# A selective scan with its channels regrouped: four states times 32 channels in each tile

**Trace summary.** One profiled execution on the slowest core, in us unless ns is written; L12 is line 12 of the kernel. 1 busy time (PEld: TensorE's weight loads), 2 busy tenths in 40 slices (PEclk: granted clock), 3 DMA queues, 4 the chain that ended last, 5 costly groups with the idle time before them and its releaser, 6 DMA issues.

```text
span 20376.4 us, 209709 instructions
## 1 busy us (share of the span) xinstructions
PE 17017.8 (84%) x52352; PEld 7152.1 (35%) x52352; DVE 16607.2 (82%) x15366; ACT 11673.1 (57%) x18543; POOL 12740.7 (63%) x5892
## 2 busy tenths in 40 slices
PE   8788888888888888888888888888888888777766
PEld 5333333333333333333333333333333333222222
DVE  0788878888788887888878887888878888899974
ACT  1566656666566665666556665666656666566641
POOL 0566656666566665666666666666666666677740
PEclk8899989999899998999989998999989999899975
DMA  3100010000100001000010001000010000000025
GB/s 114 35 30 30 30 29 30 30 30 30 29 30 30 30 30 29 30 30 30 23 36 30 30 30 29 30 30 30 30 29 30 30 30 27 7 5 5 5 86 198
DMA packets 368334, 717.96 MB, mean 35 GB/s; under 512 B 82829, under 2 KB 83827, under 8 KB 350596
## 3 DMA queue, kind: packets, MB, share of 16 engines
q1 hardware_dynamic: 358852, 647.88, 9.6%
q10 hardware_dynamic: 9216, 67.11, 0.8%
HBM read 562.82 MB, written 152.12 MB: 35 GB/s over the span
## 4 chain that ended last, share of the span: by engine, by line
PE 51%; DVE 20%; issue 20%; ACT 4%; DMA 3%; POOL 1%; DVEq 1%; SPq 0%; ACTq 0%; POOLq 0%
PE banks L441 19%; DVE banks L910 11%; PE banks L354 11%; DVE h_mem L918 5%; PE banks L419 4%; PE banks L427 4%; DMA windows_mem<-g_scr 3%; PE banks L432 2%; PE banks L448 2%; PE banks L413 2%; DVE yt L927 2%; PE banks L349 1%; PE banks L367 1%; PE banks L365 1%; ACT sp_e L647 1%
## 5 line engine op out<-in xcount | busy, mean ns | idle before, releaser
L1046 POOL TENSOR_TENSOR weighted<-h_mem,c_sb 128x1024 f32<-128x1024 f32 x4096 | 9687.5, 2369 | 5927.0 <-PE banks L441 2978.4
L918 DVE TENSOR_TENSOR_SCAN h_mem<-decay_mem,h_mem,banks 128x512 f32<-128x512 f32 x8192 | 10042.3, 1267 | 145.9
L441 PE MATMUL banks<-weighted,ident 128*128 128x512 f32 x16384 | 8248.9, 628 | 218.6 <-DVE yt L927 171.0
L910 DVE TENSOR_TENSOR banks<-u,banks 128x1024 f32<-128x1024 f32 x4096 | 4978.3, 1215 | 1205.6 <-PE banks L427 1156.4
L670 ACT ACTIVATE decay_mem<-dt,A 128x512 f32<-128x512 f32 x8192 | 5402.0, 714 | 58.2 <-POOL dt L1070 58.2
L677 ACT ACTIVATE c_sb<-banks 128x512 f32<-128x512 f32 x4096 | 2437.8, 595 | 5147.0 <-PE banks L432 5133.1
L441 PEld LDWEIGHTS banks<-weighted,ident 128*128 128x128 f32 x16384 | 3255.0, 200 | 3082.2 <-issue 2230.5
L427 PE MATMUL banks<-parts,onehot 96*128 96x512 bf16 x4096 | 1656.9, 405 | 1569.5 <-DVE h_mem L918 1531.2
L354 PE MATMUL banks<-windows_mem,w_taps 128*32 128x512 f32 (+3 forms) x12288 | 2315.0, 577 | 0.0
L427 PEld LDWEIGHTS banks<-parts,onehot 96*128 96x128 bf16 x4096 | 416.7, 102 | 4034.6 <-DVE h_mem L918 2931.8
L419 PE MATMUL banks<-dbl,dt_w 8*128 8x512 f32 x1024 | 890.4, 964 | 933.0 <-DVE parts L896 570.8
(11 more groups left out here) (121 smaller groups left out, 13576.0 us busy)
## 6 DMA issues: line engine op xcount, KB each, us to landing
windows_mem<-in_x SPq DMA_DIRECT2D x256, 1792.0 KB, 7.1
xr_scr<-xr SPq DMA_DIRECT2D x256, 256.0 KB, 2.0
h_mem<-xr_scr SPq DMA_DIRECT2D x64, 1024.0 KB
out<-h_mem ACTq DMA_DIRECT2D x64, 1024.0 KB, 9.4
g_in<-g_tok SPq DMA_DIRECT2D x256, 59.5 KB, 2.6
g_tok<-q_feat SPq DMA_DIRECT2D x8, 1088.0 KB
g_scr<-g SPq DMA_DIRECT2D x256, 34.0 KB
decay_mem<-g_scr SPq DMA_DIRECT2D x32, 136.0 KB
```

The lines of the kernel that those rows point to most:

```text
L441: last = nc.tensor.matmul(y_ps[h], ident[:, :], weighted[:, n % WRING, h, :], start=n == 0, stop=n == S - 1)
L910: nc.vector.tensor_tensor(unit_ps[n % 2], u[:, par, :, :], b_ps[n % 2][:, None, :].broadcast_to([128, HALVES, CH]), ALU.mult) \
L918: nc.vector.tensor_tensor_scan(h[:, n, half, :], decay[:, n % DRING, half, :], unit_ps[n % 2][:, half, :], h[:, n, half, CH - 1:CH], ALU.m ...
L1046: nc.gpsimd.tensor_tensor(weighted[:, n % WRING, :, :], h[:, n, :, :], c_sb[:, n % CRING, None, :].broadcast_to([128, HALVES, CH]), ALU.mu ...
```

**Timings so far.**

| what | us |
|---|---|
| median of 3 runs | 20399.04 |
| the profiled execution's own time | 20378.2 |
| its span in the trace | 20376.4 |
| busy in the span: TensorE / VectorE / GpSimd / ScalarE | 17017.8 / 16607.2 / 12740.7 / 11673.1 |
| VectorE busy from 10000 to 12000 us (TensorE) | 1687.37 (1707.82) of 2000 |
| VectorE busy from 17600 to 19200 us, in the last image (TensorE) | 1460.94 (1205.53) of 1600 |
| VectorE, 8000 to 10000 us: waits for key sums (L831), residues (L891) | 80.2 in 27 times, 52.3 in 28 |

**Task.**

```python
dbl = xm @ x_proj_w.T
dtr, Bm, Cm = jnp.split(dbl, [DT_RANK, DT_RANK + D_STATE], axis=-1)
dt = jax.nn.softplus(dtr @ dt_proj_w.T + dt_proj_b)
A = -jnp.exp(A_log)
dA = jnp.exp(dt[..., None] * A)[0]
dBx = (dt[..., None] * Bm[:, :, None, :] * xm[..., None])[0]
def step(h, inp):
    dA_t, dBx_t, C_t = inp
    h = dA_t * h + dBx_t
    return (h, h @ C_t)
_, ys = jax.lax.scan(step, h0, (dA, dBx, Cm[0]))
y = (ys[None] + Dp * xm) * jax.nn.silu(z)
```

**Patch.** A unit is now four states (one group) times 32 partitions each; a partition holds two neighbouring channels side by side. A chunk still has 16 units: 4 groups of states times 4 sets of 64 channels. dt and u are stored to DRAM for each chunk and read back four times, each row onto four partitions. B and C are spread once for a group of states. The sums over states use a 64-column matrix, two units side by side in the columns. The states live in a ring of four tiles, the product in one PSUM buffer where there were two, and several steps of the next chunk's preparation stand one to three units earlier.

```diff
+GS = 4
+GROUPS = S // GS
+PAIRS = DI // 64
+            def store_dt(f):
+                sync.wait_ge(s["dt_ready"], after(f))
+                sync.dma_start(dt_scr.rearrange("(h p) t -> p h t", h=HALVES), dt[:, :, :]).then_inc(dt_stored, 16)
+                sync.wait_ge(dt_stored, f * 16 + 32)
+                sync.sem_inc(dt_kept, 1)
...
+            def pair_rows(scr, p):
+                at = scr[64 * p:64 * p + 1, :]
+                return bass.AP(at.tensor, at.offset, [[0, GS], [2 * CH, 32], [1, 2 * CH]])
+            def spread_dt(f, p):
+                sync.wait_ge(s["decay_ready"], after(f * S - PAIRS + p))
+                sync.dma_start(dt4[:, p, :, :].rearrange("c i t -> c (i t)"), pair_rows(dt_scr, p)).then_inc(dt_spread[p], 16)
+            def spread_u(f, p):
+                sync.wait_ge(s["mixed"], after(f * S - PAIRS + p))
+                sync.dma_start(u4[:, p, :, :].rearrange("c i t -> c (i t)"), pair_rows(u_scr, p)).then_inc(u_spread[p], 16)
...
+                    if ahead:
+                        store_dt(f)
+                        spread_dt(f, 0)
+                        store_u(f)
+                        spread_dt(f, 1)
+                        spread_dt(f, 2)
+                        spread_u(f, 0)
+                        spread_dt(f, 3)
+                        spread_u(f, 1)
                     if layer0 and not last:
                         window(img + 1, local + 2, j, q + IMG_CH + 2)
+                    if ahead:
+                        spread_u(f, 2)
+                        spread_u(f, 3)
...
-            def sum_unit(q, n):
-                pe.wait_ge(s["multiplied"], after(q * S + n))
-                if n == 0:
+            def sum_units(q, m):
+                g, h = m // 2, m % 2
+                pe.wait_ge(s["multiplied"], after(q * S + 2 * m + 1))
+                if m == 0:
                     pe.wait_ge(s["y_taken"], after(q * 2 - 1))
-                for h in range(HALVES):
-                    last = nc.tensor.matmul(y_ps[h], ident[:, :], weighted[:, n % WRING, h, :],
-                                            start=n == 0, stop=n == S - 1)
+                for i in range(2):
+                    for k in range(2):
+                        last = nc.tensor.matmul(y_ps[h][64 * k:64 * k + 64, :], pick[:, i, :],
+                                                weighted[:, (2 * m + k) % WRING, i, :], start=g == 0 and i == 0,
+                                                stop=g == GROUPS - 1 and i == 1)
...
-            def mix(q, n, par):
-                if n == 0:
-                    dve.wait_ge(s["u_ready"], after(q))
-                dve.wait_ge(s["scanned"], after((q * S + n) * 2 - 2))
-                dve.wait_ge(s["b_done"], after(q * S + n))
-                nc.vector.tensor_tensor(unit_ps[n % 2], u[:, par, :, :],
-                                        b_ps[n % 2][:, None, :].broadcast_to([128, HALVES, CH]), ALU.mult) \
-                    .then_inc(s["mixed"], 1)
+            def mix(q, n):
+                g, p = n // PAIRS, n % PAIRS
+                if g == 0:
+                    dve.wait_ge(u_spread[p], q * 16 + 32)
+                if p == 0:
+                    dve.wait_ge(s["b_done"], after(q * GROUPS + g))
+                dve.wait_ge(s["scanned"], after((q * S + n) * 2 - 1))
+                nc.vector.tensor_tensor(unit_ps, u4[:, p, :, :], bc_ps[g % 2][:, None, :].broadcast_to([128, 2, CH]),
+                                        ALU.mult).then_inc(s["mixed"], 1)
...
             def gate(q, par):
-                dve.wait_ge(s["summed"], after(q * S + (S - 1)))
+                dve.wait_ge(s["summed"], after(q * (S // 2) + S // 2 - 1))
...
-                        if n == 5 and ahead:
+                        if n == 3 and ahead:
                             residues(f, 1 - par)
-                        if n == 6 and ahead:
+                        if n == 4 and ahead:
                             last_parts(f, 1 - par)
...
-                        if n == 11 and ahead:
+                        if n == 8 and ahead:
                             softplus_max(f)
```

More of the change, by code:

```diff
@@ L26 @@
 DRING = 4
-CRING = 4
-WRING = 2
+WRING = 4
+GS = 4
+GROUPS = S // GS
+PAIRS = DI // 64
+HCOLS = 2 * CH + GROUPS - 2
 BN_EPS, NORM_EPS = 1e-5, 1e-6
@@ L38 @@
 CREDIT = 80
-TAPS_AT = {9: (0, 5), 10: (5, 10), 11: (10, 15), 12: (15, 20), 13: (20, 25)}
-DECAYS_AT = {s: (s + 3,) for s in range(13)} | {13: (), 14: (16,), 15: (17, 18)}
+TAPS_AT = {8: (0, 5), 9: (5, 10), 10: (10, 15), 11: (15, 20), 12: (20, 25)}
 def after(item):
@@ L100, in program, with states @@
         zeros = sb("zeros", [1, EDGE * F])
[L101 to L105, removed]
+        h_mem = sb("h_mem", [128, WRING * 2 * HCOLS])
+        h_ring = h_mem[:, :].rearrange("c (k i t) -> c k i t", k=WRING, i=2)
+        decay_mem = sb("decay_mem", [128, DRING * 2 * CH])
+        decay = decay_mem[:, :].rearrange("c (k i t) -> c k i t", k=DRING, i=2)
+        weighted = sb("weighted", [128, WRING, 2, CH])
+        spread_mem = sb("spread_mem", [128, 2 * PAIRS * 2 * CH])
+        spread = spread_mem[:, :].rearrange("c (a p i t) -> c a p i t", a=2, p=PAIRS, i=2)
+        dt4, u4 = spread[:, 0, :, :, :], spread[:, 1, :, :, :]
+        def states(par, n):
+            first = GROUPS - 1 - n // PAIRS + (CH - 1 if par else 0)
+            return h_ring[:, n % WRING, :, first:first + CH]
         y_relu = sb("y_relu", [128, CH])
@@ L139, in program @@
         mom = sb("mom", [128, 4])
-        fin_x = [h_mem[:, k * FIN:(k + 1) * FIN] for k in range(FIN_BUFS)]
-        fin_y = [h_mem[:, k * FIN:(k + 1) * FIN] for k in (FIN_BUFS, FIN_BUFS + 1)]
+        fin_x = [spread_mem[:, k * FIN:(k + 1) * FIN] for k in range(FIN_BUFS)]
+        fin_y = [h_mem[:, k * FIN:(k + 1) * FIN] for k in range(2)]
         fin_g = [decay_mem[0:F, 0:FIN], decay_mem[0:F, FIN:2 * FIN],
@@ L170, in program @@
         xr_stored, image_stored, mv_loaded = sem("xr_stored"), sem("image_stored"), sem("mv_loaded")
+        dt_stored, u_stored = sem("dt_stored"), sem("u_stored")
+        dt_kept, u_kept = sem("dt_kept"), sem("u_kept")
+        dt_spread = [sem(f"dt_spread{p}") for p in range(PAIRS)]
+        u_spread = [sem(f"u_spread{p}") for p in range(PAIRS)]
         fin_loaded = [sem(f"fin_loaded{p}") for p in range(FIN_BUFS)]
@@ L198, in _ @@
         def _(sync):
-            for x in (*feat_stored, xr_stored, image_stored, *out_stored):
+            for x in (*feat_stored, xr_stored, image_stored, dt_stored, u_stored, *dt_spread, *u_spread, *out_stored):
                 sync.sem_inc(x, 16)
@@ L237, in store_features, with store_u @@
                 sync.dma_start(g_scr[:, bass.ds(f * CH, CH)], g[EDGE * F:KM, par, :]).then_inc(feat_stored[par], 16)
+            def store_dt(f):
[3 more added lines that the diff above has]
+                sync.sem_inc(dt_kept, 1)
+            def store_u(f):
+                sync.wait_ge(s["u_ready"], after(f))
+                sync.dma_start(u_scr.rearrange("(h p) t -> p h t", h=HALVES), u[:, :, :]).then_inc(u_stored, 16)
+                sync.wait_ge(u_stored, f * 16 + 32)
+                sync.sem_inc(u_kept, 1)
+            def pair_rows(scr, p):
[7 more added lines that the diff above has]
+                sync.dma_start(u4[:, p, :, :].rearrange("c i t -> c (i t)"), pair_rows(u_scr, p)).then_inc(u_spread[p], 16)
             def store_xr(q):
@@ L264, in body @@
                     q = img * IMG_CH + local
-                    if not (last and j == BODY - 1):
-                        store_features(q + 1, (j + 1) % 2)
+                    f = q + 1
+                    ahead = not (last and j == BODY - 1)
+                    if ahead:
+                        store_features(f, (j + 1) % 2)
                     if not last:
@@ L279, in section @@
                         window(img + 1, p, p, (img + 1) * IMG_CH + p)
+                f0 = img * IMG_CH
+                store_dt(f0)
+                for p in range(PAIRS):
+                    spread_dt(f0, p)
+                store_u(f0)
+                for p in range(PAIRS):
+                    spread_u(f0, p)
                 body(img, 0, layer0, first=True)
@@ L457, in body @@
                     for n in range(S):
[L458 to L467, removed]
+                        if n % 2 == 1 and n >= 3:
+                            sum_units(q, (n - 3) // 2)
+                        if n == 1 and prev:
+                            sum_units(q - 1, 7)
+                        if n % 4 == 2:
+                            g = n // 4 + 1
+                            if g < GROUPS:
+                                spread_c(q, g, par)
+                            elif ahead:
+                                spread_c(f, 0, 1 - par)
+                        if n % 4 == 3:
+                            g = n // 4 + 1
+                            if g < GROUPS:
+                                spread_b(q, g, par)
+                            elif ahead:
```

(105 more changed lines are left out.)

103 lines of the change are left out of this document (57 added, 46 removed).

**Predicted.** VectorE was taken to set the pace, with TensorE making it wait. A steady chunk of about 69 us for 74, 224 times, saves 1100 us; the last image gains perhaps 60, eight starts cost 140: about 19380 us, range 18980 to 19780.

**Outcome.** The kernel now needs 28.0% more time.

| | us |
|---|---|
| before (4 runs) | 20399.07 (20397.71 to 20402.26) |
| after (4 runs) | 26119.92 (26093.92 to 26131.92) |
| ratio after to before, 95% interval | 1.2802 [1.2780, 1.2825] |
| the profiled execution's span after | 26130.1 |

The kernel is 5721 us slower, where about 1000 us faster was forecast. Between 10000 and 12000 us it now makes 336 products, 2000 x 16 / 336 = 95.2 us a chunk for the 75.7 of before.

A forecast was written before the change was run, and what follows sets the result against it.

The forecast's parts named there:

- 3 us for a copy: Reading dt and u back: a 512 KB copy estimated at 3 us, from a 256 KB store's 2.0 and 1792 KB window's 7.1.
- ten copies fill some 37 us of a chunk: DMA queue in a steady chunk: ten copies and the window take some 37 us and fit.
- The rival named beforehand: DMA queue: at 8 us a copy it needs 77 us a chunk, kernel about 21600 us; chance of slower 0.10.
- the waits would go: VectorE's waits on B (4.8 us a chunk), on key sums (about 3 us) and part of that for residues should go.
- the softplus: Softplus, placed earlier in the chunk: some 2.5 us a chunk of waiting for it expected.
- the single product buffer: VectorE's products must wait for both scans, starting 0.13 us later each, a cost of 2.1 us a chunk.
- the last image: Last image, with less TensorE work and VectorE already busy 91% of the time: expected to gain perhaps 60 us.
- the sums in pairs: TensorE's sums over states in 64-column pairs: tiles overlap, so their 850.9 us should nearly halve.
- the starts: Starts of the eight images: copies add perhaps 17 us at each, eight starts cost 140 us.

**Why the prediction was wrong.**

**The main cause** of the 28% is the shape of the copies' source. Its outermost dimension is the four repeats, and with that a 512 KB copy takes 5.0 us, about 102 GB/s with 0.2 to 0.3 of the DMA engines busy. With the 32 rows put outermost (fast copies, below), and the same bytes and repeats, the copies reach some 400 GB/s and the kernel takes 21426.99 us instead of 26119.92: 4693 of the 5721 us lost. With nearly distinct rows and the outermost four kept it takes 25977.29 us, so it is the four and not the repeats of rows that makes the copies slow. The Trainium skill, "DMA: Bandwidth & Descriptors", section "Rules for kernel authors", warns of just this, a leading zero-stride broadcast of c copies that confines a DMA to at most c engines. The kernels agree: without the four there are 24576 packets more for the 2048 copies.

**The step that failed first: 3 us for a copy.** It was put between two rows of the trace before, a 256 KB store and a 1792 KB window, by bytes alone. Both of those have 128 partitions outermost; the copy has four. Bytes were the wrong measure, the shape of the access decided, and 5.0 us was measured. At the 400 GB/s reached with the rows outermost, 512 KB would take an estimated 1.3 us.

**The step that failed with it: ten copies fill some 37 us of a chunk, "and fit".** The room was counted over the whole chunk. But dt is ready only late in it, and each copy may overwrite its tile only after the chunk's last reader, so that all eight come at the end. In the trace after, one chunk's dt is stored at 10160.8 us and its last copy issued at 10207.1, and the four products that need the copies of u wait 27.7 us together; a chunk takes 95.2 us for the 75.7 of before. The rival named beforehand, copies of 8 us and a queue that alone fills 77 us, erred on the copy's time but had the direction; the queue need not be full all the time to hold the chunk up.

**The step that failed even with fast copies: the waits would go.** The forecast was 69 us a steady chunk for 74; with the rows outermost one measured 76.89 for 73.65. The waits on B should have vanished with 8 spreads a chunk instead of 32; they are 4.8 us a chunk, as before. The wait on the key sums did vanish, but the one in front of the residues, forecast to shrink, rose from 1.87 to 5.18 us. The 4.8 us that stayed and the 3.3 us by which the other rose are 8.1 us, and the steady chunk misses its forecast by 7.9. Fewer instructions did not make TensorE punctual. It works in order, each step waits for another engine, and its projections now run at 1.2 GHz: the granted clock is 0.50 in the stretch of the z projection (10060.4 to 10068.6 us with fast copies), after a wait of 6.33 us for ScalarE, and that matmul takes 1082 ns for the 617 of before, when the wait was 0.47 us and the clock 1.00 (10048.5 to 10053 us). ScalarE for its part waits 3.77 us for VectorE's gate of the chunk before, since the change moved the SiLU from unit 3 to unit 1; before, it waited for nothing there. This chain is read from the trace, and no run undoes it. Moving the residues and what follows one or two units later, SiLU left early, took away their wait and put a longer one in front of B (22167.10 and 22730.66 us). All waits together give 0.52 us of the 3.24 by which the steady chunk is longer than before, as the key sums' gain offsets the residues' loss.

**Near the size by luck: the softplus.** 2.5 us a chunk of waiting for it was expected. The wait is 0.16 us in the same chunk; it is VectorE's maximum itself that grew, unforeseen, from 1.20 to 3.18 us, 1.98 of the 3.24 us. Over the whole traces its median goes from 1.75 to 3.18 us.

**Right mechanism, wrong size: the single product buffer.** A product right behind a scan pair does start 2.48 us after it for 2.36. But that was charged to all 16 units, 2.1 us; in the same chunk with fast copies, 7 products follow a pair directly and 9 come behind another operation or a wait, so it is 0.84 us.

**The wrong sign: the last image.** It should have gained some 60 us. With fast copies it loses 194: a chunk takes 75.0 us for 68.3, and the wait in front of the residues rises there from 1.4 to 5.3 us.

**Right: the sums in pairs and the starts.** The sums' busy time should have nearly halved; it fell from 850.9 us for 26.4 chunks (32.2 a chunk) to 494.0 for 25.2 (19.6 a chunk) with fast copies. With 128-column weights again, the kernel with fast copies is 779 us slower. The starts of the eight images cost 149 us with fast copies, for the 140 expected; with the slow copies it is more, 189.8 us from gate to gate across a change of image, for the 129.6 of before and the 148.7 with fast copies.

What stays open: whether the remaining waits on B and on the residues could be had away, for instance with SiLU and the projections back in unit 3 or with banks of their own for B and C, wasn't tried. The parts of the last 5% are read from traces and not undone one by one. Only the maximum's was undone in passing: with fast copies and the residues and the softplus two units later its median is 1.20 us, and the waits on B grew by more (394.1 us in 2000 for 121.8).

**What to carry to other kernels.**

Price a DMA by the outermost dimension of its access, not by bytes alone: put many rows outermost and repeats inside, and compare the DMA's busy share with its rate, since a low share at a low rate means idle engines. Count the room for transfers from the moment when their data and their buffer are free, not over the whole period. Taking work from an engine that others wait for helps only if it is late because of that work; where it waits in order for other engines, the wait moves along the chain.

**What the runs showed of the hardware that was not expected.**

- The speed follows the access pattern as it is after dimensions that lie end to end are joined. Four blocks of 32 steps, end to end, were as fast as 32 rows outermost (21421.56 us and 21426.99) and left as many packets (802626); four blocks that overlap a little were nearly as slow as the four repeats (25977.29 us and 26119.92), again with as many packets as they (778049 and 778050).
- A confined copy holds up its queue: issuing two copies of u took 15.2 us after the change and 4.3 us with fast copies, and the median window landed in 26.7 us, where it took 7.1 before the change and 10.0 with fast copies.
- VectorE's maximum of two SBUF tensors took 3.18 us where GpSimd's product had begun 0.08 us before it (with fast copies), and 1.20 us where it began 0.25 us ahead of GpSimd's, which then took 3.03 us for 2.19 (with fast copies and the residues and the softplus two units later):

```profile
10093.80 5.33 POOL L1129 TENSOR_TENSOR weighted<-h_mem,c_sb 128x1024 f32<-128x1024 f32 x2
10093.88 3.18 DVE L981 SCALAR_TENSOR_TENSOR sp_c<-sp_e,sp_c 128x1024 f32<-128x1024 f32 x1 [0.16 <-POOL sp_c L1147]
```

```profile
10046.50 1.20 DVE L981 SCALAR_TENSOR_TENSOR sp_c<-sp_e,sp_c 128x1024 f32<-128x1024 f32 x1
10046.75 3.03 POOL L1129 TENSOR_TENSOR weighted<-h_mem,c_sb 128x1024 f32<-128x1024 f32 x1 [0.94 <-DVE h_mem L999]
```

The Trainium skill, "VectorE: DVE Perf Modes", section "Two Vector instructions with no wait between them", says that VectorE's second SBUF read interface is shared with GpSimd. The trace agrees so far as the two of them slow each other: in both cases the one that started second took longer.
